# Two graph-attention layers: the second layer's context made token-major, with its softmax sums from a ones column of h

### What is the reference?

```python
def _L1_gnn_ref(feat_in, adj, W, b, w_src, w_dst, H_w, H_b):
    h = jnp.einsum('bnd,ade->bane', feat_in, W)
    th = jnp.tanh(h)
    attn_src = jnp.einsum('bane,aeo->bano', th, w_src)
    attn_dst = jnp.einsum('bane,aeo->bano', th, w_dst)
    attn = attn_src + jnp.swapaxes(attn_dst, 2, 3)
    attn = jnp.where(attn >= 0, attn, 0.2 * attn)
    attn = jnp.where(~adj[:, None, :, :], -999.0, attn)
    attn = jax.nn.softmax(attn, axis=-1)
    feat_out = jnp.einsum('banm,bame->bane', attn, h) + b
    feat_out = jnp.swapaxes(feat_out, 1, 2).reshape(...)
    feat_out = jax.nn.elu(feat_out)
    gate = jax.nn.sigmoid(feat_in @ H_w.T + H_b)
    return gate * feat_out + (1.0 - gate) * feat_in
x = _layernorm(x + _L0_gnn_ref(x, ...), axis=-1)    # 6 heads of 64, masked by adj
x = _layernorm(x + _L1_gnn_ref(x, adj, ...), axis=-1)
```

### Which lines change?

The second layer's exponentials are transposed without being normalised. h gets a 33rd column of ones for each head, so the context product, now with tokens on the partitions, gives each row's sum beside its values; VectorE takes the reciprocals of the sums from PSUM and multiplies the context by them, and GpSimd adds the bias. The context, the gate, ELU, u and z are token-major, and the two sums, the reciprocals, the two multiplications of the probabilities and the transposes of z go. The gate product has tokens as its stationary side: two groups of 384 columns in place of three of 256, each begun by one more matmul that adds the gate's bias (its high and low rows, 33 partitions, against ones). x1 has four buffers, as it is read again two steps later; steps are unrolled by four. The weights of the terms come in one transfer in place of eight. The order of the work on VectorE, GpSimd and ScalarE is changed too (that of ScalarE is not shown: ELU's parts and `exp1` come later, `exp0` after `tanh`, the first gate eviction ahead of the last one of p1T, and both ahead of `result`).

```diff
-        x1 = sb("x1", [P, G, D])
-        x1T = [sb(f"x1T{i}", [P, KT, C]) for i in range(2)]
+        x1 = [sb(f"x1_{i}", [P, G, D]) for i in range(PHASES)]
+        x1T = sb("x1T", [P, KT, C])
...
-        h = [sb(f"h{i}", [P, G, D]) for i in range(2)]
+        h = [sb(f"h{i}", [P, G, KT, E, HEADS_PER_TILE]) for i in range(2)]
...
-        gate = [sb(f"gate{i}", [P, KT, C]) for i in range(2)]
+        gate = [sb(f"gate{i}", [P, G, D]) for i in range(2)]
...
+            for i in range(2):
+                pool.memset(h[i][:, :, :, DH1, :], 1.0).then_inc(s_const, 1)
...
-            def second_probs1(T, par, on):
-                if on(3):
-                    wait(pool, s_rec1, T, on, 3, 2, 2)
-                    pool.tensor_tensor(a1_part(1), a1_part(1), stat1(2, 1), ALU.mult).then_inc(s_p1b, 1)
...
+            def biased(T, par, on):
+                if on(4):
+                    wait(pool, s_av, T, on, 4, 2, 2)
+                    t = av[:, :, :].rearrange("p b (h e) -> p (b h) e", e=DH1)
+                    pool.tensor_tensor(t, t, b1_rep[:, :].unsqueeze(1).broadcast_to([P, G * H1, DH1]), ALU.add).then_inc(s_biased, 1)
...
+                biased(T, par, on)
+                x_low(T, par, on)
+                x1_low(T, par, on)
                 sub1(T, par, on, 0)
-                x1_low(T, par, on)
                 sub1(T, par, on, 1)
-                x_low(T, par, on)
+                biased_x(T, par, on)
                 sub0(T, par, on)
-                second_probs1(T, par, on)
                 z_inverse_std(T, par, on)
+                y_inverse_std(T, par, on)
                 z_shift(T, par, on)
-                y_inverse_std(T, par, on)
                 probs0(T, par, on)
-                biased_x(T, par, on)
...
-                    act.activation(h[par][:, g, :], bank[g][:, 0:D], ACT.Copy).then_inc(s_h_sb, 1)
+                    act.activation(h[par][:, g, :, 0:DH1, :], bank[g][:, 0:D].rearrange("p (f e q) -> p f e q", e=DH1, q=HEADS_PER_TILE), ACT.Copy).then_inc(s_h_sb, 1)
...
-                    act.activation(gate[par][:, m, :], bank[1 - m % 2][:, 0:C], ACT.Tanh,
-                                   bias=hb_half[:, m:m + 1], scale=0.5).then_inc(s_gate_sb, 1)
+                    act.activation(gate[par][:, b, :], bank[1 - b][:, 0:D], ACT.Tanh, scale=0.5).then_inc(s_gate_sb, 1)
...
-            def sum1(T, par, on, part):
-                if on(3):
-                    wait(dve, s_exp1, T, on, 3, 2, part + 1)
-                    dve.tensor_reduce(stat1_out(1, part), a1_part(part), AX.X, ALU.add).then_inc(s_sum1, 1)
-
-            def recip1(T, par, on, part):
-                if on(3):
-                    wait(dve, s_sum1, T, on, 3, 2, part + 1)
-                    dve.reciprocal(stat1_out(2, part), stat1_out(1, part)).then_inc(s_rec1, 1)
-
-            def first_probs1(T, par, on):
-                if on(3):
-                    wait(dve, s_rec1, T, on, 3, 2, 1)
-                    dve.tensor_tensor(a1_part(0), a1_part(0), stat1(2, 0), ALU.mult).then_inc(s_p1a, 1)
...
+            def inverse1(T, par, on):
+                if on(4):
+                    wait(dve, s_pv1, T, on, 4, 1, 1)
+                    dve.reciprocal(inv1[:, :, :], pair[1][:, :, 0:H1 * E].rearrange("p b (h e) -> p b h e", e=E)[:, :, :, DH1]).then_inc(s_inv1, 1)
+
+            def averaged(T, par, on, b):
+                if on(4):
+                    wait(dve, s_inv1, T, on, 4, 1, 1)
+                    wait(dve, s_u1, T, on, 5, 1, 1)
+                    dve.tensor_tensor(heads_of(av[:, b, :]), context1(b)[:, :, 0:DH1],
+                                      inv1[:, b, :].unsqueeze(2).broadcast_to([P, H1, DH1]), ALU.mult).then_inc(s_av, 1)
...
+                    dve.scalar_tensor_tensor(u[:, :, :], el[:, :, :], -1.0, av[:, :, :], ALU.add, ALU.max).then_inc(s_u1, 1)
...
-                    dve.bn_stats(ln[1][:, g, :], pair[1][:, :, g * KT * N:(g + 1) * KT * N]).then_inc(s_bn2, 1)
+                    dve.bn_stats(ln[1][:, b, :], z[:, b, :]).then_inc(s_bn2, 1)
...
-                minus_x1(T, par, on)
+                inverse1(T, par, on)
+                averaged(T, par, on, 0)
+                averaged(T, par, on, 1)
                 leaky(T, par, on, 0)
-                gated(T, par, on)
+                leaky(T, par, on, 1)
                 mask1(T, par, on, 0)
-                leaky(T, par, on, 1)
                 max1(T, par, on, 0)
-                plus_x1(T, par, on)
                 mask1(T, par, on, 1)
                 max1(T, par, on, 1)
-                sum1(T, par, on, 0)
+                elu(T, par, on)
+                minus_x1(T, phase, on)
                 scores_out(T, par, on, 0)
-                recip1(T, par, on, 0)
                 scores_out(T, par, on, 1)
+                gated(T, par, on)
                 ctx_low(T, par, on, 0)
+                ctx_low(T, par, on, 1)
                 max0(T, par, on)
-                ctx_low(T, par, on, 1)
-                edge_bias(T, par, on)
-                sum1(T, par, on, 1)
-                recip1(T, par, on, 1)
+                plus_x1(T, phase, on)
                 z_stats(T, par, on, 0)
                 z_stats(T, par, on, 1)
+                edge_bias(T, par, on)
+                residual(T, par, on, 0)
+                sum0(T, par, on)
+                y_stats(T, par, on, 0)
                 z_moments(T, par, on, 0)
-                z_moments(T, par, on, 1)
-                residual(T, par, on, 0)
-                first_probs1(T, par, on)
                 residual(T, par, on, 1)
-                y_stats(T, par, on, 0)
                 terms_low(T, par, on)
-                sum0(T, par, on)
                 y_stats(T, par, on, 1)
                 y_moments(T, par, on, 0)
                 y_moments(T, par, on, 1)
-                normalised(T, par, on, 0)
+                z_moments(T, par, on, 1)
                 recip0(T, par, on)
-                normalised(T, par, on, 1)
+                normalised(T, phase, on, 0)
+                normalised(T, phase, on, 1)
...
-                if on(4):
-                    wait_apart(pe, *last(T, on, (s_z, 4, 1, 1)),
-                               *last(T, on, (s_x1t_sb, 2, 2, 2)))
-                    flipped(2, lambda i: z[:, i % KT, i // KT * P:(i // KT + 1) * P], G * KT).then_inc(s_zt, 1)
...
-                for m in range(KT):
-                    if on(2):
-                        if m == 0:
+                if on(2):
+                    if not on(3):
+                        pe.wait_ge(s_prep, BIAS0_READY - 1)
+                        pe.wait_ge(s_hb, 2)
+                    for b in range(2):
+                        if b == 0:
                             wait_last(pe, T, on, (s_y, 1, 2, 2), (s_h_sb, 2, 2, 2))
-                        elif m == 1:
+                        else:
                             wait(pe, s_terms_lo, T, on, 2, 1, 1)
-                        else:
-                            wait(pe, s_gate_sb, T, on, 2, 3, 1)
-                        product(bank[1 - m % 2][:, 0:C], weight("hw", slice(m * P, (m + 1) * P)),
-                                tokens(x1h, x1l, slice(0, C))).then_inc(s_gate, 1)
+                        o = bank[1 - b][:, 0:D]
+                        pe.matmul(o, ones_rows[:, :], hb_rows[:, :], start=True, stop=False)
+                        product(o, tokens(x1h, x1l, slice(b * P, (b + 1) * P)), weight("hw", slice(0, D)), begun=True).then_inc(s_gate, 1)
                 if on(3):
                     wait_apart(pe, *last(T, on, (s_t1_sb, 3, 2, 2)), *last(T, on, (s_t1b_sb, 3, 2, 2)),
-                               *last(T, on, (s_res, 4, 2, 2), (s_x1t_sb, 2, 2, 2)))
-                    for f in range(KT):
-                        for g in range(G):
-                            for b in range(2):
-                                t = slice(b * N, (b + 1) * N)
-                                for q in range(HEADS_PER_TILE):
-                                    head = f * HEADS_PER_TILE + q
-                                    mm = pe.matmul(bank[2 + b][q * DH1:(q + 1) * DH1, (2 * f + g) * N:(2 * f + g + 1) * N],
-                                                   h[prev][t, g, head * DH1:(head + 1) * DH1],
-                                                   p1T[t, g, q % 2, q // 2 * KT + f, :], start=True, stop=True)
+                               *last(T, on, (s_x1t_sb, 2, 2, 2)))
+                    for other in range(2):
+                        for f in range(KT):
+                            for q in range(HEADS_PER_TILE):
+                                head = f * HEADS_PER_TILE + q
+                                for b in range(2):
+                                    t, g = slice(b * N, (b + 1) * N), b ^ other
+                                    mm = pe.matmul(bank[2 + g][t, head * E:(head + 1) * E],
+                                                   p1T[t, g, q % 2, q // 2 * KT + f, :], h[prev][t, g, f, :, q], start=True, stop=True)
```

(152 more changed lines are left out.)

60 lines of the change are left out of this document (28 added, 32 removed).

### Where does the old version spend its time?

One profiled execution on the slowest core, in us unless ns is written; L12 is line 12 of the kernel. 1 busy time (PEld: TensorE's weight loads), 2 busy tenths in 40 slices (PEclk: granted clock), 3 DMA queues, 4 the chain that ended last, 5 costly groups with the idle time before them and its releaser, 6 DMA issues. The chain is left out here.

```text
span 960.2 us, 33474 instructions
## 1 busy us (share of the span) xinstructions
PE 879.2 (92%) x13094; PEld 803.6 (84%) x13094; DVE 728.1 (76%) x1229; ACT 620.7 (65%) x1256; POOL 523.4 (55%) x467
## 2 busy tenths in 40 slices
PE   4899999999999999999999999999999999995541
PEld 4788998989989998989999898998999899995441
DVE  2546877887988788789888887798878878886653
ACT  3445777676667776766677766676777676665442
POOL 4335555566565655665655556656565566554321
PEclk9999999999999999999999999999999999997775
DMA  7201122211111121101111111101111110000000
GB/s 208 87 22 39 42 60 58 58 57 28 32 53 56 56 56 56 55 26 33 53 56 56 56 56 56 33 27 52 56 56 56 56 56 21 25 20 22 24 22 33
DMA packets 51614, 47.40 MB, mean 49 GB/s; under 512 B 18800, under 2 KB 51440, under 8 KB 51568
## 3 DMA queue, kind: packets, MB, share of 16 engines
q1 hardware_dynamic: 51568, 46.76, 16.8%
HBM read 32.58 MB, written 14.16 MB: 49 GB/s over the span
## 5 line engine op out<-in xcount | busy, mean ns | idle before, releaser
L441 POOL TENSOR_TENSOR a<-a,st 128x768 f32<-128x768 f32 x64 | 114.3, 1785 | 209.0 <-DVE st L759 209.0
L781 DVE SCALAR_TENSOR_TENSOR u<-el,b_neg,pair 128x384 f32<-128x384 f32 x64 | 36.4, 611 | 93.3 <-ACT el L598 93.3
L877 PE MATMUL pair<-xh,wq_hi 128*128 128x256 f32 x288 | 88.0, 306 | 20.4 <-POOL xl L403 12.9
L503 ACT ACTIVATE qT<-pair,bq_col 128x256 f32<-128x256 f32 x96 | 45.6, 475 | 71.4 <-PE pair L879 71.4
L877 PE MATMUL pair<-x1h,hw_hi 128*128 128x256 f32 x288 | 83.0, 288 | 0.1
L877 PEld LDWEIGHTS pair<-xh,wq_hi 128*128 128x128 f32 x288 | 54.8, 190 | 31.9 <-issue 30.4
L878 PE MATMUL pair<-xl,wq_hi 128*128 128x256 f32 x288 | 81.2, 282 | 0.0
L879 PE MATMUL pair<-xh,wq_lo 128*128 128x256 f32 x288 | 81.2, 282 | 0.0
L877 PE MATMUL pair<-xh,wk_hi 128*128 128x256 f32 x288 | 81.0, 281 | 0.0
L878 PE MATMUL pair<-xl,wk_hi 128*128 128x256 f32 x288 | 80.8, 280 | 0.0
L879 PE MATMUL pair<-xh,wk_lo 128*128 128x256 f32 x288 | 80.8, 280 | 0.0
(11 more groups left out here) (128 smaller groups left out, 3092.6 us busy)
## 6 DMA issues: line engine op xcount, KB each, us to landing
xt<-x_feat SPq DMA_DIRECT2D x32, 384.0 KB, 3.5
xtok<-x_tok SPq DMA_DIRECT2D x32, 384.0 KB, 3.2
out<-res SPq DMA_DIRECT2D x32, 384.0 KB, 2.5
terms_scratch<-terms SPq DMA_DIRECT2D x96, 16.0 KB
adj<-adj_heads SPq DMA_DIRECT2D x32, 32.0 KB, 3.1
adj<-adj_nodes SPq DMA_DIRECT2D x64, 16.0 KB, 2.6
sum_left<-terms_scratch SPq DMA_DIRECT2D x64, 12.0 KB
sum_right<-terms_scratch SPq DMA_DIRECT2D x32, 24.0 KB
```

What stands on the lines that cost most here:

```text
L441: pool.tensor_tensor(a1_part(part), a1_part(part), stat1(0, part), ALU.subtract).then_inc(s_sub1, 1)
L503: act.activation(qT[:, m, :], bank[1 - m % 2][:, 0:C], ACT.Identity, bias=bq_col[:, m:m + 1]).then_inc(s_qk_sb, 1)
L781: dve.scalar_tensor_tensor(tokens_of(u, g), tokens_of(el, g), b1_neg1[:, :], six(bank[2 + g]), ALU.add, ALU.max).then_inc(s_u1, 1)
L877: pe.matmul(out_ap, lh, rh, start=(k == 0), stop=False)
```

### How long did it take before?

| | before |
|---|---|
| time, median of 3 (lowest to highest) | 962.53 us (961.96 to 963.67) |
| profiled execution: time, span | 962.95 us, 960.2 us |
| granted TensorE clock, mean | 0.968 |
| PE busy | 879.2 us (92%) |
| VectorE (DVE) busy | 728.1 us (76%) |
| ScalarE (ACT) busy | 620.7 us (65%) |
| GpSimd (POOL) busy | 523.4 us (55%) |

### What was expected?

The prediction took TensorE to bound the steady steps: +0.45 us from its groups and a 0.4 us wait, +0.85 us in some 30 steps, +25 us, less 6 us for the start and end, gave 980 us, range 957 to 1000.

### Did it help?

The edit cost 10.1% of the run time.

The changed kernel takes 1059.22 us (median of 4, 1058.34 to 1061.88) where the kernel before takes 962.68 us: 1.1007 times as long (95% interval 1.0984 to 1.1030), 96.5 us more. Spans of the profiled executions: 1056.7 and 960.2 us.

What follows compares the result with a forecast made beforehand.

Steps and rivals of the forecast that it cites:

- What bounds the kernel: Steady steps: TensorE sets the time, busy for 237 of 240 us with hardly a wait; VectorE is next with 198.
- The context: Second layer's context product on TensorE: 96 records at 19 ns take 1.8 us instead of 1.10, +0.7 us a step.
- The gate product: Gate product on TensorE, two bias matmuls included: 3.63 us by columns instead of 3.27, +0.36 us a step.
- The transposes of z: TensorE in each step: the twelve transposes of z go, which saves about 0.6 us.
- The new wait: Ahead of the gate product: TensorE waits an estimated 0.4 us a step for VectorE's second residual.
- Start and end: Emptying pipeline and shorter start: operations leave a chain of waits in three or four steps, -6 us together.

### Why was the prediction right in direction and wrong in size?

The prediction gave 980 us, at most 1000; 1059.22 us was measured, 96.5 us more than before where 17 were forecast.

**What bounds the kernel: right.** The prediction had TensorE set the steady steps, and its groups carry the loss: a step went from 27.4 to 30.8 us while VectorE's busy share fell from 76 to 72%.

**The context: right in mechanism, mis-sized by a factor of three. This is the main cause.** A record is an entry of the profile, two for each of these small matmuls; a block is a part of the array that takes such a matmul by itself. The prediction counted 19 ns for a record of 64x64 weights in two blocks, after the 18 ns of the first layer's context, which has four blocks; that is +0.7 us a step. It saw that only two blocks work, but priced a record there like one in four blocks and gave no reason; that would hold if half the columns made up for half the blocks. It took 32 ns a record: 1.10 us became 3.10 us, +2.00. A record holds its block for about 65 ns (2 blocks x 32 ns), though 33 columns pass and not 64; the first layer's records, with 64 columns, hold theirs for about 68 ns (48 of them in 0.81 us are 17 ns each, in 4 blocks). Half the columns bought almost nothing, and half the blocks cost nearly a factor of two. With the same records placed and ordered so that all four 64x64 blocks take turns, the group took 1.64 us, 17 ns a record, and the kernel 1010.62 us: 48.6 of the 96.5 us. That form leaves two of a chunk's four graphs in each other's place; no run shows one that puts them right. A dense h in place of the one read in steps of four elements gave only 0.18 us a step. The Trainium skill, "TensorEngine Tiling (Array Packing)", Tiling Modes, lists four independent tiles of 64x64 and eight of 64x32, and says that different tiles load and multiply in parallel; the trace agrees, with 32 ns a record in two tiles and 17 ns in four.

The old form had eight blocks because its weights, h, were 32 columns wide and put the heads side by side on the output's partitions. Token-major puts 64 tokens of a graph there, with the probabilities as weights, and both halves of the tokens were kept on their own half of the array: eight blocks of 64x32 at work became two of 64x64, which are half of the array. The cost is less than the factor of four between eight and two: a record took 11.5 ns with eight blocks, so it held its block for some 92 ns, and 32 ns with two.

**The gate product: counted by columns, and wrong.** +0.36 us a step was forecast, +1.04 measured. The two bias matmuls of 33 rows cost 0.46 us each, not the 0.18 that their 384 columns give: without them the product took 3.38 us, against 3.27 before and 4.31 with them, and the kernel 1030.45 us, 28.8 us less.

**The transposes of z: no saving.** The prediction took off 0.6 us a step for them, by their duration. They stood where TensorE waits for the eviction of h anyway: with 2 of the 12 left in the kernel before, the time stayed (964.11 us, ratio 0.9986 to 1.0024), and the transposes of h started no sooner. That step of the sum was wrong.

**The new wait: forecast, but smaller than it was and by another chain.** The prediction had 0.4 us ahead of the gate product, from 1.25 us more of VectorE's own work between its first scores and its second residual. TensorE waits 0.64 us a step more than before: 0.46 at the transposes of h and 0.18 ahead of the gate product. VectorE's stretch did grow by 1.27 us, but that it came so near was luck: an operation counted at 0.95 us took 2.21 beside GpSimd, and VectorE stood 0.30 us for an exponential. In a run with four edits, told below, in which TensorE has no such waits, the same stretch took 8.70 us and that operation 0.94. Both waits belong to one chain over GpSimd, which has 27% of the span in the profile's chain of waits: x1's low half, both subtractions of the second layer's softmax, the biased x and the first layer's subtraction run back to back for 10.1 us, then come exponential, sum and second residual. With h's second eviction moved ahead of the second layer's exponential, the first wait went and came back ahead of the gate product (0.60 us), and the time stayed at 1060.89 us. With the first layer's subtraction moved ahead of the biased x as well, and TensorE's groups shorter, no wait was left ahead of the gate product.

**Start and end: too hopeful.** 6 us less were forecast. Nothing came off the start (the first context group began at 100.3 us in both), and 3.4 us off the end, about what the step that leaves the loop cost once.

**What stays open.** Four blocks alone took off 48.6 us and the missing bias matmuls alone 28.8, together 77.4 of 96.5 us. With both, h's second eviction ahead of the second exponential, and GpSimd's first-layer subtraction ahead of the biased x, the kernel took 986.38 us. Its ordinary step is 27.8 us, 0.4 over the kernel before, which is 11 us in 28 steps; six steps with a pause of TensorE cost 23 us more, and the end is 10 us shorter. The pause is 1.7 to 2.3 us at the start of five rounds of four steps and 2.04 us in the step that leaves the loop, mostly with a lower clock behind it. The changed kernel has one of that size only where it leaves the loop (2.16 us), and what TensorE waits for there the profile doesn't show. Nor does a run show why a matmul of 33 rows ahead of a product costs 0.46 us.

### What carries over to other kernels?

Price small matmuls by the time a record holds its block, divided by the blocks that work at once, here 65 ns by two or 68 ns by four, and take that time from a record of the same weights; before a product is turned round, count the blocks of the new form. A few extra matmuls of another shape, such as the bias of 33 rows here, can cost more than their columns. Work that stands in front of a wait is free, and removing it saves nothing: look at what the next group of that engine waits for.

### What did the runs show of the hardware?

- A record of 64x64 weights and 33 columns holds its block for about 65 ns in two blocks (3.10 us for 96) and 68 ns in four (1.64 us for 96); one with 64 columns in four blocks also for about 68 ns (0.81 us for 48).
- VectorE's `u - x1`, with both inputs in SBUF, took 2.48 to 2.49 us in 27 of 32 steps; the operation ahead of it, of the same size and also from SBUF, 0.95. It begins while GpSimd works on x1's low half. In the step that leaves the loop GpSimd is idle then, and the same operation took 0.96 us:

```profile
514.29 1.88 POOL L448 TENSOR_TENSOR x1l<-x1T,x1h 128x768 fp32r<-128x768 f32 x1 [2.07 <-ACT x1T L558]
514.49 2.49 DVE L794 TENSOR_TENSOR u<-u,x 128x768 f32<-128x768 f32 x1
...
917.42 0.96 DVE L794 TENSOR_TENSOR u<-u,x 128x768 f32<-128x768 f32 x1
```

The Trainium skill, "SBUF — State Buffer", Who interferes with whom, gives VectorE and GpSimd one shared pair of ports with an exclusive lock. The trace fits: GpSimd's operation ends at 516.17 us, and the 0.81 us from there to VectorE's end are about one operation alone. That GpSimd's work makes the difference the 0.96 us show; that the ports are the way no run isolated.
- In the run with four edits TensorE paused for 1.95 us and started again at 501.64 us. Its granted clock was 1.00 until 502.8 us, 0.50, the 1.2 GHz level, from 503.0 to 509.5, and then 1.00 again. After a pause of 2.08 us in the same run, which ended at 733.03 us, it stayed at 1.00.
